# A recommendation network on one core: written-out programs, and the last 128 rows in four blocks with the features stationary in column tiles

## The chip, the core and the metric

One core of a Trainium2 chip runs the kernel. The metric is the device time of one launch in microseconds, lower being better. The kernel before has a median of 154.22 us over 3 runs (152.48 to 154.74). The core's engines are named as in the profile: PE is TensorE (with PEld for its weight loads), ACT is ScalarE, DVE is VectorE, POOL is GpSimd, SP is SyncE; a q behind a name (SPq, POOLq) is that engine's own queue of instructions and DMAs.

## The reference

A batch of 512 rows has 13 dense numbers and 26 indices each. Every index picks a row of 32 floats from a table of its own (12,500 rows for each of 26 features) and one float from a second table. Everything is float32.

```python
emb = emb_tables[f_idx, x_sparse]          # 512 x 26 x 32
lin = lin_tables[f_idx, x_sparse]          # 512 x 26
linear_logit = lin.sum(axis=1)
s = emb.sum(axis=1)
fm_logit = 0.5 * ((s * s).sum(axis=-1) - (emb * emb).sum(axis=(1, 2)))
h = jnp.concatenate([emb.reshape(emb.shape[0], F * D), x_dense], axis=1)   # 512 x 845
h = jax.nn.relu(h @ W0 + b0)               # 1024
h = jax.nn.relu(h @ W1 + b1)               # 512
h = jax.nn.relu(h @ W2 + b2)               # 256
dnn_logit = (h @ Wout + bout)[:, 0]
return jax.nn.sigmoid(linear_logit + fm_logit + dnn_logit)
```

An index outside the table is wrapped and clamped into it, as the reference's indexing does.

## The kernel before, in words

The batch is 16 blocks of 32 rows, in 4 groups of 4 blocks (128 rows, WIDTH). The two tables are joined into one of 33 floats a row. A gather (L185) is one indirect DMA that POOL issues: it brings 128 table rows, one to a partition. Four features of one block (a quad) fill one gather, and the last two features of two blocks (a pair) fill another. A group so has 2 pair gathers and 24 quad gathers (6 quads for each of 4 blocks), 26 in all, and the batch 104. They go slice by slice: the pair slice first (ORDER starts with it), then quads 0 to 5.

DVE transposes each slice by 32x32 pieces (L260, L266) into x_t, so that features lie on the partitions and 128 rows along them; it copies the linear column away and then copies the next group's indices of this slice into group_id (place_ids, L247), after which POOL may gather the slice again. The receiving buffers quad_rows and pair_rows hold one group alone.

PE multiplies in the natural way for this layout: a 128x128 piece of the weights is stationary, the slice with its 128 rows moves (L316). Layer 0 has 7 slices by 8 columns of pieces (56 products), layer 1 has 32 products, layer 2 has 8, and 5 small ones make the sum over features (L359) and the logit (L363 to L370). ACT adds the bias and applies relu (L384) between the layers, squares for the pairwise term (L391) and applies the sigmoid (L399). DVE sums (L276 to L304).

Each engine runs its program once per group in a hardware loop (Fori), with semaphores between the engines; an engine's instructions run in the order written. SP issues the weight loads (L163, L175), each after a wait for an earlier slice's gather, so that they are spread over the first group and the start of the second. At the end SP stores the 512 results (L179).

## Time and profile before

| what | value |
|---|---|
| median of 3 runs | 154.22 us (152.48 to 154.74) |
| span of the profiled execution | 152.2 us |
| PE busy with matmuls, instructions | 108.6 us (71%), 808 |
| DVE busy | 33.5 us (22%) |
| ACT busy | 23.7 us (16%) |
| POOL busy | 98.6 us (65%) |
| mean granted TensorE clock | 0.922 of full |
| moved by DMA | 8.08 MB, 53 GB/s over the span |

The span runs from the first to the last instruction of the profiled execution; the runs' times hold a little more around it, and the median is 2.0 us above this span. Busy shares are averages over the whole span. Issuing DMAs from SP is not counted as busy, whereas POOL's gathers are, since POOL works out their descriptors. Each product of the program is two matmul records and two weight-load records in the trace (404 products, 808 records); the text calls one such half a pass.

### The profile page before, as it was taken

The numbers are of one execution on the slowest core, as the hardware profiler recorded it, in microseconds if no ns is written. First come the engines' busy times: TensorE is split into PE (matmuls) and PEld (weight loads), VectorE is DVE, ScalarE is ACT, GpSimd is POOL, SyncE is SP. The second block draws the span as 40 slices with busy tenths as digits, with TensorE's granted clock in tenths as the row PEclk, the third lists the DMA queues.
The fourth block names the chain that finished last, engine by engine and source line by source line (L and its number), as shares of the span: only waits on it lengthen the run. The fifth ranks groups of instructions, "written<-read, shape, count | busy, mean of one in ns | idle before, by whom it ended". The sixth has DMA issues, their size and how long they took to land.

```text
span 152.2 us, 2252 instructions
## 1 busy us (share of the span) xinstructions
PE 108.6 (71%) x808; PEld 103.1 (68%) x808; DVE 33.5 (22%) x140; ACT 23.7 (16%) x74; POOL 98.6 (65%) x108
## 2 busy tenths in 40 slices
PE   0048557628681699996999993296999947629994
PEld 0047547617671698995998983186998947529993
DVE  2221101110663110112760011106621101116500
ACT  3000000000430033000714000004333000006233
POOL 0577777777777777777777777777777777720000
PEclk9999996995997589999999999959999995996999
DMA  2742355336565611111111111111101111110000
GB/s 43 234 130 61 129 151 151 74 94 155 116 182 113 197 13 13 13 13 13 13 13 13 13 13 13 13 14 14 14 12 12 17 14 14 13 9 0 0 0 1
DMA packets 6614, 8.08 MB, mean 53 GB/s; under 512 B 2425, under 2 KB 4729, under 8 KB 6612
## 3 DMA queue, kind: packets, MB, share of 16 engines
q1 hardware_dynamic: 3284, 6.29, 14.1%
q0 software_dynamic: 3328, 1.76, 9.7%
q8 instruction: 1, 0.02, 0.0%
q14 instruction: 1, 0.01, 0.0%
HBM read 8.05 MB, written 0.00 MB: 53 GB/s over the span
## 4 chain that ended last, share of the span: by engine, by line
POOL 61%; issue 24%; PE 9%; DMA 3%; POOLq 1%; DVE 1%; ACT 0%; ACTq 0%
POOL quad_rows L185 56%; PE ps L316 8%; POOL pair_rows L185 5%; DMA quad_rows<-table,group_id 2%; DMA slot<-slots 1%; POOLq L61 1%; POOLq L209 0%; PE ps_row L367 0%; ACT probs L399 0%; POOLq L196 0%; DVE x_t L266 0%; PE ps_row L363 0%; PE ps_row L370 0%; PE ps L359 0%; DVE group_id L230 0%
## 5 line engine op out<-in xcount | busy, mean ns | idle before, releaser
L185 POOL DMA_INDIRECT quad_rows<-table,group_id x96 | 90.8, 945 | 29.3 <-issue 29.3
L316 PE MATMUL ps<-x_t,w_sb 128*128 128x128 f32 (+1 forms) x448 | 65.8, 314 | 36.5 <-DVE x_t L266 26.8
L316 PEld LDWEIGHTS ps<-x_t,w_sb 128*128 128x128 f32 (+1 forms) x448 | 62.1, 225 | 40.2 <-DVE x_t L266 29.5
L316 PE MATMUL ps<-h,w_sb 128*128 128x128 f32 x320 | 38.8, 284 | 5.0 <-DMA w_sb<-w 5.0
L316 PEld LDWEIGHTS ps<-h,w_sb 128*128 128x128 f32 x320 | 38.2, 200 | 5.4 <-issue 5.4
L384 ACT ACTIVATE h<-ps,col 128x128 f32<-128x128 f32 x56 | 16.6, 372 | 123.3 <-PE ps L316 123.3
L266 DVE STREAM_TRANSPOSE x_t<-quad_rows 128x128 f32<-128x128 f32 x24 | 7.4, 310 | 94.7 <-DMA quad_rows<-table,group_id 94.7
L185 POOL DMA_INDIRECT pair_rows<-table,group_id x8 | 7.7, 960 | 6.4 <-issue 6.4
L297 DVE TENSOR_REDUCE sq_sum<-x_sq 128x128 f32<-128x768 f32 x4 | 6.0, 1491 | 4.6 <-ACT x_sq L392 4.6
L276 DVE TENSOR_REDUCE emb_sum<-x_t 128x128 f32<-128x768 f32 x4 | 6.0, 1492 | 2.4 <-PE ps L316 2.4
L247 DVE COPY group_id<-row_id 128x4 int32 (+1 forms) x28 | 4.7, 168 | 0.0
L391 ACT ACTIVATE x_sq<-x_t 128x768 f32<-128x768 f32 x4 | 3.5, 880 | 0.0
L268 DVE COPY lin<-quad_rows 128x4 f32<-128x4 f32 x24 | 3.1, 131 | 0.0
L260 DVE STREAM_TRANSPOSE x_t<-pair_rows 64x64 f32<-64x64 f32 x8 | 1.9, 238 | 4.4 <-DMA pair_rows<-table,group_id 3.7
L367 PE MATMUL ps_row<-h,col 128*1 128x128 f32 x16 | 2.4, 272 | 0.0
L399 ACT ACTIVATE probs<-ps_row,col 1x128 f32 x4 | 1.4, 358 | 2.9 <-PE ps_row L370 2.9
L367 PEld LDWEIGHTS ps_row<-h,col 128*1 128x1 f32 x16 | 1.3, 82 | 0.4
L359 PE MATMUL ps<-emb_sum,col 128*128 128x128 f32 x8 | 1.5, 275 | 0.0
L370 PE MATMUL ps_row<-s_sq,weight 128*1 128x128 f32 x8 | 1.5, 272 | 0.0
L363 PE MATMUL ps_row<-row_part,weight 128*1 128x128 f32 x8 | 1.5, 270 | 0.0
L404 ACT ACT_TABLE_LOAD x1 | 1.3, 1283 | 0.7 <-PEq L452 0.7
L392 ACT ACTIVATE x_sq<-x_t 64x128 f32<-64x128 f32 x4 | 1.3, 314 | 0.0
(26 smaller groups left out, 14.5 us busy)
## 6 DMA issues: line engine op xcount, KB each, us to landing
w_sb<-w SPq DMA_DIRECT2D x11, 512.0 KB, 3.6
quad_rows<-table,group_id POOLq DMA_INDIRECT x96, 2.5
w_sb<-w SPq DMA_DIRECT2D x1, 308.0 KB
pair_rows<-table,group_id POOLq DMA_INDIRECT x8
slot<-slots SPq DMA_DIRECT2D x1, 78.0 KB, 2.7
col<-columns SPq DMA_DIRECT2D x1, 72.5 KB, 4.0
slot<-slots SPq DMA_DIRECT2D x1, 26.0 KB, 2.2
dense<-dense_t SPq DMA_DIRECT2D x1, 26.0 KB
```

The lines of the kernel that those rows point to most:

```text
L61: with ExitStack() as ctx:
L185: pool.indirect_dma_start(out=dst, out_offset=None, in_=table, in_offset=bass.IndirectOffsetOnAxis(ap=index, axis=0),).then_inc(gathered[s ...
L247: nc.vector.tensor_copy(slice_ids(group_id, k), slice_ids(row_id[:, bass.ds(number * GROUP_IDS, GROUP_IDS)], k)).then_inc(ids_ready[k], 1)
L260: nc.vector.transpose(both[:, :, h, :], pair_rows[h * PAIR:(h + 1) * PAIR, :, 0:D])
L266: nc.vector.transpose(x_t[:, k, :].rearrange("p (n b) -> p n b", b=BLOCK), quad_rows[:, k, :, 0:D]).then_inc(x_ready, 1)
L268: nc.vector.tensor_copy(lin[:, k, :], quad_rows[:, k, :, D]).then_inc(taken, 1)
L276: nc.vector.tensor_reduce(emb_sum[:], x_t[:, 0:QUADS].rearrange("p q b -> p b q"), AX.X, ALU.add).then_inc(sum_step, 1)
L297: nc.vector.tensor_reduce(sq_sum[:], x_sq[:, 0:QUADS].rearrange("p q b -> p b q"), AX.X, ALU.add).then_inc(sum_step, 1)
L316: return nc.tensor.matmul(ps_, w[0:rhs.shape[0], k, m * P:m * P + P], rhs, start=start, stop=stop, skip_group_check=True)
L367: nc.tensor.matmul(logit_row, col[:, WOUT + k:WOUT + k + 1], h3[:, k, :], start=False, stop=False, skip_group_check=True)
L384: nc.scalar.activation(h[:, m, :], ps_, ACT.Relu, bias=col[:, bias_at + m:bias_at + m + 1]).then_inc(ready, 1)
L391: nc.scalar.activation(x_sq[:, 0:QUADS], x_t[:, 0:QUADS], ACT.Square)
```

## The change

The loops are gone: every engine's program is written out, group by group. quad_rows, pair_rows, x_t and the hidden layers are now resident for the whole batch (16 blocks), so that nothing is copied out of the way, no gather waits for a buffer, and POOL reads its indices straight from row_id. The wait of POOL is on the two pieces of the index arithmetic alone. The bias of layer 0 is an extra row of w0 beside a row of ones in x_t, and relu of layer 0 works on two pieces in one instruction. Squares are taken of the gathered rows with an accumulated sum along the row. SP issues all weight loads one behind the other, with no wait; the weights of layer 1 come in 2 loads in place of 4, and two small loads are added (out_weight, bias_row). The results are stored in two pieces.

Three groups of 4 blocks (12 blocks) go as before. The last four blocks (TAILS) go through the layers one at a time. For them the operands of PE change places: the block's features (x_t, 128x32) are stationary and the weights move. An output of 1024, 512 or 256 columns is split into four quarters (quarter, in_quarter), each written to its own 32 partitions of PSUM, which is a column tile of 32 columns of the array. A slice of layer 0 is so four products with 256 moving columns each, layer 1 has 8 slices of four products with 128 moving columns, layer 2 has 4 slices of four with 64; each of layers 1 and 2 has four more products ahead for the bias. After each layer ACT applies relu and DVE transposes the result by 32x32 pieces (h1_t, h2_t) to make it the next stationary operand. The last product with Wout is done by DVE, with an accumulated sum (L373 of the new kernel). PE, DVE and ACT interleave block n+1's layer 0 with block n's later layers.

The diff, cut to what the prediction speaks of:

```diff
-GROUP = 4
...
+GROUPS = [range(0, 4), range(4, 8), range(8, 12)]
+TAILS = range(12, 16)
+QUARTERS = P // BLOCK
...
+        tail_l0 = [ps1[:, n, 0, :] for n in range(2)]
+        tail_l1 = [ps1[:, 2 + n, 0, 0:H2 // QUARTERS] for n in range(2)]
+        tail_l2 = [ps2[:, n, 0, 0:H3 // QUARTERS] for n in range(2)]
+        tail_s = ps3[0:BLOCK, 0, 0:D]
+        tail_row = ps_row[0:1, 0:BLOCK]
...
-            for i, k in enumerate(ORDER[1:]):
-                if i:
-                    before = ORDER[i - 1]
-                    sp.wait_ge(gathered[before], arrived(before, 1))
+            for k in range(QUADS):
                 sp.dma_start(w0_sb[:, k, :], w0[k * P:k * P + P, :]).then_inc(w0_loaded[k], 16)
             w1_rows = w1.rearrange("(m p) n -> p m n", p=P)
-            for piece in range(W1_PIECES):
-                if piece < 2:
-                    before = ORDER[SLICES - 2 + piece]
-                    sp.wait_ge(gathered[before], arrived(before, 1))
-                else:
-                    before = ORDER[piece - 2]
-                    sp.wait_ge(gathered[before], arrived(before, 2))
-                some = slice(piece * M1 // W1_PIECES, (piece + 1) * M1 // W1_PIECES)
-                sp.dma_start(w1_sb[:, some, :], w1_rows[:, some, :]).then_inc(w1_loaded[piece], 16)
+            half = M1 // 2
+            for n in range(2):
+                sp.dma_start(w1_sb[:, n * half:(n + 1) * half, :], w1_rows[:, n * half:(n + 1) * half, :]
+                             ).then_inc(w1_loaded[n], 16)
             sp.dma_start(w2_sb[:], w2.rearrange("(m p) n -> p m n", p=P)).then_inc(w2_loaded, 16)
...
+            for g, blocks in enumerate(GROUPS):
+                if g < 2:
+                    pool.wait_ge(ids_ready, g + 1)
+                for pair in range(blocks[0] // 2, blocks[-1] // 2 + 1):
+                    gather(gathered[g][TAIL_SLICE], pair_rows[:, pair, :], pair_column(g, pair))
+                for q in range(QUADS):
+                    for b in blocks:
+                        gather(gathered[g][q], quad_rows[:, q, b, :], quad_column(g, q, b))
+            for pair in range(TAILS[0] // 2, PAIRS):
+                gather(tail_pairs, pair_rows[:, pair, :], tail_column(0, TAILS[0]) - PAIRS + pair)
+            for n, b in enumerate(TAILS):
+                for q in range(QUADS):
+                    gather(tail_gathered[n][q], quad_rows[:, q, b, :], tail_column(q, b))
...
+            turn_tail(0, range(QUADS))
+            dve.wait_ge(tail_out_loaded, 16)
+            for n in range(len(TAILS)):
+                more = n + 1 < len(TAILS)
+                if more:
+                    turn_tail(n + 1, [0])
+                for part_ in range(2):
+                    dve.wait_ge(r1_ready, 2 * n + part_ + 1)
+                    nc.vector.transpose(h1_t[:, n, part_ * M1 // 2:(part_ + 1) * M1 // 2, :],
+                                        r1[:, n, part_ * P:(part_ + 1) * P].rearrange("p (c i) -> p c i", i=BLOCK)
+                                        ).then_inc(h1_t_ready, 1)
+                if more:
+                    turn_tail(n + 1, [1, 2])
+                sum_tail(n)
+                dve.wait_ge(r2_ready, n + 1)
+                nc.vector.transpose(h2_t[:, n], r2[:, n, :].rearrange("p (c i) -> p c i", i=BLOCK)
+                                    ).then_inc(h2_t_ready, 1)
+                if more:
+                    turn_tail(n + 1, [3])
+                dve.wait_ge(tail_l2_done, n + 1)
+                nc.vector.scalar_tensor_tensor(r3[:, n, :], tail_l2[n % 2], 0.0, out_weight[:], ALU.max, ALU.mult,
+                                               accum_out=dnn[:, n:n + 1]).then_inc(dnn_ready, 1)
+                if more:
+                    turn_tail(n + 1, [4, 5])
...
+            def quarter(weights, j):
+                return weights.rearrange("p (c j i) -> p j c i", j=QUARTERS, i=BLOCK)[:, j]
+            def in_quarter(ps_, j):
+                return ps_[j * BLOCK:(j + 1) * BLOCK, :].rearrange("p (c i) -> p c i", i=BLOCK)
+            def tail_l0_slices(n, places):
+                for i in places:
+                    k = ORDER[i]
+                    rows_ = TAIL if k == TAIL_SLICE else P
+                    pe.wait_ge(tail_x_ready[n], i + 1)
+                    for j in range(QUARTERS):
+                        mm = nc.tensor.matmul(in_quarter(tail_l0[n % 2], j), x_t[0:rows_, k, tail_cols[n]],
+                                              quarter(w0_sb[0:rows_, k, :], j), start=(i == 0), stop=(i == SLICES - 1),
+                                              skip_group_check=True)
+                    if i == SLICES - 1:
+                        mm.then_inc(tail_l0_done, 1)
+            def tail_l1_all(n):
+                for j in range(QUARTERS):
+                    nc.tensor.matmul(in_quarter(tail_l1[n % 2], j), first_one[:], quarter(bias_row[:, 0:H2], j),
+                                     start=True, stop=False, skip_group_check=True)
+                for c in range(M1):
+                    if c % (M1 // 2) == 0:
+                        pe.wait_ge(h1_t_ready, 2 * n + c // (M1 // 2) + 1)
+                    for j in range(QUARTERS):
+                        mm = nc.tensor.matmul(in_quarter(tail_l1[n % 2], j), h1_t[:, n, c, :],
+                                              quarter(w1_sb[:, c, :], j), start=False, stop=(c == M1 - 1),
+                                              skip_group_check=True)
+                mm.then_inc(tail_l1_done, 1)
+            def tail_l2_all(n):
+                for j in range(QUARTERS):
+                    nc.tensor.matmul(in_quarter(tail_l2[n % 2], j), first_one[:], quarter(bias_row[:, H2:], j),
+                                     start=True, stop=False, skip_group_check=True)
+                pe.wait_ge(h2_t_ready, n + 1)
+                for c in range(M2):
+                    for j in range(QUARTERS):
+                        mm = nc.tensor.matmul(in_quarter(tail_l2[n % 2], j), h2_t[:, n, c, :],
+                                              quarter(w2_sb[:, c, :], j), start=False, stop=(c == M2 - 1),
+                                              skip_group_check=True)
+                mm.then_inc(tail_l2_done, 1)
+            def tail_sum(n):
+                pe.wait_ge(tail_emb_ready, n + 1)
+                nc.tensor.matmul(tail_s, col[:, SEL:SEL + BLOCK], emb_sum[:, tail_cols[n]], start=True, stop=True
+                                 ).then_inc(tail_s_done, 1)
+            def tail_logits(n):
+                if n == 0:
+                    pe.wait_ge(probs_ready, len(GROUPS))
+                else:
+                    pe.wait_ge(tail_probs, n)
+                pe.wait_ge(tail_part_full, n + 1)
+                nc.tensor.matmul(tail_row, part[:, TAILS[n]:TAILS[n] + 1], col[:, SEL:SEL + BLOCK],
+                                 start=True, stop=False, skip_group_check=True)
+                pe.wait_ge(tail_s_sq, n + 1)
+                nc.tensor.matmul(tail_row, weight[:, 2:3], s_sq[:, tail_cols[n]], start=False, stop=False,
+                                 skip_group_check=True)
+                pe.wait_ge(dnn_ready, n + 1)
+                nc.tensor.matmul(tail_row, dnn[:, n:n + 1], col[:, SEL:SEL + BLOCK],
+                                 start=False, stop=True, skip_group_check=True).then_inc(tail_logit, 1)
+            pe.wait_ge(one_set, 1)
+            pe.wait_ge(tail_bias_loaded, 16)
+            tail_l0_slices(0, range(SLICES))
+            for n in range(len(TAILS)):
+                more = n + 1 < len(TAILS)
+                if more:
+                    tail_l0_slices(n + 1, [0, 1])
+                tail_l1_all(n)
+                if more:
+                    tail_l0_slices(n + 1, [2, 3])
+                tail_sum(n)
+                tail_l2_all(n)
+                if more:
+                    tail_l0_slices(n + 1, [4])
+                tail_logits(n)
+                if more:
+                    tail_l0_slices(n + 1, [5, 6])
...
+            for n, b in enumerate(TAILS):
+                act.wait_ge(tail_l0_done, n + 1)
+                for part_ in range(2):
+                    half = slice(part_ * P, (part_ + 1) * P)
+                    nc.scalar.activation(r1[:, n, half], tail_l0[n % 2][:, half], ACT.Relu).then_inc(r1_ready, 1)
+                act.wait_ge(tail_x_ready[n], SLICES)
+                if n % 2 == 0:
+                    nc.scalar.activation(pair_squares[:, b // 2, :], pair_rows[:, b // 2, 0:D], ACT.Square,
+                                         accum_out=pair_sq[:, b // 2:b // 2 + 1])
+                nc.scalar.activation(quad_squares[:, b], quad_rows[:, :, b, 0:D], ACT.Square,
+                                     accum_out=quad_sq[:, b:b + 1]).then_inc(tail_squares, 1)
+                act.wait_ge(tail_l1_done, n + 1)
+                nc.scalar.activation(r2[:, n, :], tail_l1[n % 2], ACT.Relu).then_inc(r2_ready, 1)
+                act.wait_ge(zeroed, 3)
+                act.wait_ge(tail_s_done, n + 1)
+                nc.scalar.activation(s_sq[0:BLOCK, tail_cols[n]], tail_s, ACT.Square).then_inc(tail_s_sq, 1)
+                act.wait_ge(tail_logit, n + 1)
+                nc.scalar.activation(probs[:, tail_cols[n]], tail_row, ACT.Sigmoid,
+                                     bias=col[0:1, BOUT:BOUT + 1]).then_inc(tail_probs, 1)
```

On PE the place is the end of the program, behind the third group. Before, one turn of the loop holds a group, and the fourth group is this turn once more. Names: x_t is the transposed slice, w_sb a weight, h a hidden layer, ps a PSUM tile; a width such as 128x128 is the output's partitions by columns.

```order
L316 MATMUL ps<-h,w_sb 128x128 x13
L351 ISA
L316 MATMUL ps<-h,w_sb 128x128 x2
L351 REGISTER_ALU
L316 MATMUL ps<-h,w_sb 128x128 x2
L351 REGISTER_ALU
L316 MATMUL ps<-h,w_sb 128x128 x2
L351 REGISTER_ALU
L316 MATMUL ps<-h,w_sb 128x128 x2
L358 REGISTER_ALU
L359 MATMUL ps<-emb_sum,col 128x128
```

Now the program behind the third group's logit goes on with the first single block (7 slices of four, and then 8 products of the second block), its bias and layer 1, 8 more products of the second block, and so on:

```order
L443 MATMUL ps_row<-h,col 1x128 x2
L465 MATMUL ps<-w_sb,x_t 32x256 x36
L473 MATMUL ps<-bias_row,first_one 32x128 x4
L479 MATMUL ps<-w_sb,h_t 32x128 x32
L465 MATMUL ps<-w_sb,x_t 32x256 x8
L498 MATMUL ps<-emb_sum,col 32x32
L486 MATMUL ps<-bias_row,first_one 32x64 x4
L491 MATMUL ps<-w_sb,h_t 32x64 x16
L465 MATMUL ps<-w_sb,x_t 32x256 x4
L507 MATMUL ps_row<-col,part 1x32
```

The 101 products of the fourth group have become 28 + 36 + 20 + 4 for each of four blocks, 352 in all, none of which has more than 32 stationary columns.

On POOL the whole program of before stands in one turn of its loop, which runs four times:

```order
L209 ISA
L185 DMA pair_rows<-table,group_id 128x33 x2
L185 DMA quad_rows<-table,group_id 128x33 x24
L209 REGISTER_ALU
L209 COMPARE_AND_BRANCH
```

Now it is written out:

```order
L221 DMA pair_rows<-table,row_id 128x33 x2
L221 DMA quad_rows<-table,row_id 128x33 x24
L221 DMA pair_rows<-table,row_id 128x33 x2
L221 DMA quad_rows<-table,row_id 128x33 x24
L221 DMA pair_rows<-table,row_id 128x33 x2
```

The 104 gathers are the same in number and size; only in the last 24 has the order changed, from quad by quad to block by block, so that six gathers complete a block.

## Rows read from the trace of the kernel before

**Rows 1.** The page: span, busy time by engine, PE's clock, chain that ended last.

```profile
span 152.2 us, 2252 instructions
PE 108.6 (71%) x808; PEld 103.1 (68%) x808; DVE 33.5 (22%) x140; ACT 23.7 (16%) x74; POOL 98.6 (65%) x108
...
PEclk9999996995997589999999999959999995996999
...
POOL 61%; issue 24%; PE 9%; DMA 3%; POOLq 1%; DVE 1%; ACT 0%; ACTq 0%
```

**Rows 2.** Timeline, start: start us, us, engine, line, operation, [idle before <- releaser].

```profile
3.45 0.19 DVE L230 TENSOR_TENSOR group_id<-wrapped,slot 128x26 int32<-128x26 f32 x1
...
4.73 1.08 POOL L185 DMA_INDIRECT pair_rows<-table,group_id  x1 [4.28 <-issue]
...
7.36 0.94 POOL L185 DMA_INDIRECT quad_rows<-table,group_id  x1 [0.30 <-issue]
```

**Rows 3.** Timeline, the last group, from its last gather to the store.

```profile
131.49 2.05 PE L316 MATMUL ps<-x_t,w_sb 128*128 128x128 f32 x16 [1.50 <-DVE x_t L266]
...
133.61 0.94 POOL L185 DMA_INDIRECT quad_rows<-table,group_id  x1 [0.30 <-issue]
135.99 0.31 DVE L266 STREAM_TRANSPOSE x_t<-quad_rows 128x128 f32<-128x128 f32 x1 [4.43 <-DMA quad_rows<-table,group_id]
...
136.35 3.68 PE L316 MATMUL ps<-x_t,w_sb 128*128 128x128 f32 x16 [2.81 <-DVE x_t L266]
...
137.50 0.63 ACT L384 ACTIVATE h<-ps,col 128x128 f32<-128x128 f32 x2 [20.80 <-PE ps L316]
...
149.77 0.38 PE L370 MATMUL ps_row<-s_sq,weight 128*1 128x128 f32 x2
150.28 0.36 ACT L399 ACTIVATE probs<-ps_row,col 1x128 f32 x1 [0.71 <-PE ps_row L370]
150.67 0.27 SPq L179 DMA_DIRECT2D out<-probs  x1
```

**Rows 4.** Timeline, the third group's end: its last gather, then PE.

```profile
101.08 0.94 POOL L185 DMA_INDIRECT quad_rows<-table,group_id  x1 [0.30 <-issue]
...
104.04 2.05 PE L316 MATMUL ps<-x_t,w_sb 128*128 128x128 f32 x16 [1.49 <-DVE x_t L266]
105.93 9.10 PE L316 MATMUL ps<-h,w_sb 128*128 128x128 f32 x80
...
115.39 0.60 PE L367 MATMUL ps_row<-h,col 128*1 128x128 f32 x4
115.83 0.38 PE L370 MATMUL ps_row<-s_sq,weight 128*1 128x128 f32 x2
116.23 7.41 PE L316 MATMUL ps<-x_t,w_sb 77*128 77x128 f32 x64
```

**Rows 5.** Groups by form: line, engine, shapes, count | busy us, mean ns | idle before.

```profile
L185 POOL DMA_INDIRECT quad_rows<-table,group_id x96 | 90.8, 945 | 29.3 <-issue 29.3
...
L384 ACT ACTIVATE h<-ps,col 128x128 f32<-128x128 f32 x56 | 16.6, 372 | 123.3 <-PE ps L316 123.3
...
L266 DVE STREAM_TRANSPOSE x_t<-quad_rows 128x128 f32<-128x128 f32 x24 | 7.4, 310 | 94.7 <-DMA quad_rows<-table,group_id 94.7
...
L359 PE MATMUL ps<-emb_sum,col 128*128 128x128 f32 x8 | 1.5, 275 | 0.0
...
L367 PEld LDWEIGHTS ps_row<-h,col 128*1 128x1 f32 x16 | 1.3, 82 | 0.4
...
L359 PEld LDWEIGHTS ps<-emb_sum,col 128*128 128x128 f32 x8 | 1.2, 192 | 0.0
...
L304 DVE SCALAR_TENSOR_TENSOR row_part<-sq_sum,lin_wide 128x128 f32<-128x128 f32 x4 | 1.2, 292 | 0.3 <-DVE sq_sum L300 0.2
```

**Rows 6.** The gathers by their tile quad_rows: from issue to landing.

```profile
DMA to landing us min/median/max: 2.3/2.5/3.7
```

**Rows 7.** Busy time in stretches: us, PE, PEld, DVE, ACT, POOL, PE's clock, DMA, GB/s.

```profile
10.00:41.00 31.00, 19.88 (x110) 18.53 (x110) 3.61 (x19) 0.85 (x4) 23.43 (x25) 0.89 0.43 116
...
104.00:135.00 31.00, 25.23 (x202) 24.09 (x202) 7.53 (x31) 5.47 (x18) 23.24 (x25) 0.94 0.12 14
```

More of the change, by code:

```diff
@@ L22, with pair_column, quad_column, tail_column @@
 BANK = 512
-GROUP = 4
-def deepfm(nc, table, slots, w0, w1, w2, dense_t, columns, out):
+QUADS = 6
+SLICES = QUADS + 1
+TAIL_SLICE = QUADS
+ORDER = [TAIL_SLICE] + list(range(QUADS))
+GROUPS = [range(0, 4), range(4, 8), range(8, 12)]
+TAILS = range(12, 16)
+QUARTERS = P // BLOCK
+def pair_column(group, pair):
+    before = sum(len(g) // 2 * (2 * QUADS + 1) for g in GROUPS[:group])
+    return before + pair - GROUPS[group][0] // 2
+def quad_column(group, quad, block):
+    blocks = GROUPS[group]
+    return pair_column(group, blocks[0] // 2) + len(blocks) // 2 + quad * len(blocks) + block - blocks[0]
+def tail_column(quad, block):
+    first = sum(len(g) // 2 * (2 * QUADS + 1) for g in GROUPS)
+    return first + len(TAILS) // 2 + (block - TAILS[0]) * QUADS + quad
+def deepfm(nc, table, slots, w0, w1, w2, dense_t, columns, tail_bias, tail_out, out):
     rows, ROW = table.shape
@@ L116, in deepfm @@
         w0_loaded = [sem(f"w0_loaded{k}") for k in range(SLICES)]
-        w1_loaded = [sem(f"w1_loaded{k}") for k in range(W1_PIECES)]
+        w1_loaded = [sem(f"w1_loaded{k}") for k in range(2)]
         w2_loaded = sem("w2_loaded")
@@ L152, in _ @@
         def _(sp):
-            for n, some in enumerate((slice(0, GROUP_IDS), slice(GROUP_IDS, GATHERS))):
+            for n, some in enumerate((slice(0, FIRST), slice(FIRST, GATHERS))):
                 sp.dma_start(slot[:, :, some], slots[:, :, some]).then_inc(slot_loaded[n], 16)
-            sp.dma_start(dense[PAIR:TAIL, :], dense_t).then_inc(dense_loaded, 16)
-            sp.dma_start(w0_sb[0:TAIL, QUADS, :], w0[QUADS * P:IN, :]).then_inc(w0_loaded[QUADS], 16)
+            sp.dma_start(x_t[PAIR:TAIL, TAIL_SLICE, :], dense_t).then_inc(dense_loaded, 16)
@@ new lines, in _ @@
+            sp.dma_start(out_weight[:], tail_out).then_inc(tail_out_loaded, 16)
+            sp.wait_ge(zeroed, 3)
+            sp.dma_start(bias_row[0:1, :], tail_bias).then_inc(tail_bias_loaded, 16)
+            whole = out.rearrange("(a b) -> a b", a=1)
+            grouped = TAILS[0] * BLOCK
+            sp.wait_ge(probs_ready, len(GROUPS))
+            sp.dma_start(whole[:, 0:grouped], probs[:, 0:grouped]).then_inc(stored, 16)
+            sp.wait_ge(tail_probs, len(TAILS))
+            sp.dma_start(whole[:, grouped:], probs[:, grouped:]).then_inc(stored, 16)
@@ new lines, in sum_group @@
+                nc.vector.tensor_tensor(wide[:, cols(g)].rearrange("p (n b) -> p n b", b=BLOCK),
+                                        part[:, some].unsqueeze(2).to_broadcast([P, len(blocks), BLOCK]),
+                                        col[:, SEL:SEL + len(blocks) * BLOCK].rearrange("p (n b) -> p n b", b=BLOCK),
+                                        ALU.mult).then_inc(wide_ready, 1)
+            row_ids(0, slice(0, FIRST))
+            row_ids(1, slice(FIRST, GATHERS))
+            nc.vector.memset(bias_row[:], 0.0).then_inc(zeroed, 1)
@@ L363, in multiply_group @@
-                nc.tensor.matmul(logit_row, weight[:, 0:1], row_part[:], start=True, stop=False,
+                        mm = layer(l2_out[m], w2_sb, m, k, h2[:, k, cols(g)],
+                                   start=(k == 0 and m == 0), stop=(k == M2 - 1))
+                mm.then_inc(l2_done, 1)
+                pe.wait_ge(wide_ready, g + 1)
+                nc.tensor.matmul(logit_row, weight[:, 0:1], wide[:, cols(g)], start=True, stop=False,
+                                 skip_group_check=True)
@@ new lines, in square_group @@
+            def square_group(g):
+                blocks = GROUPS[g]
+                for pair in range(blocks[0] // 2, blocks[-1] // 2 + 1):
+                    nc.scalar.activation(pair_squares[:, pair, :], pair_rows[:, pair, 0:D], ACT.Square,
+                                         accum_out=pair_sq[:, pair:pair + 1])
+                for b in blocks:
+                    done = nc.scalar.activation(quad_squares[:, b], quad_rows[:, :, b, 0:D], ACT.Square,
+                                                accum_out=quad_sq[:, b:b + 1])
+                done.then_inc(squares_ready, 1)
```

463 lines of the change are left out of this document (253 added, 210 removed).

## The prediction

> **What bounds the kernel now.** I read the chain that ended last first [rows 1]: POOL holds 61% of it and "issue", the time between two of POOL's gathers, most of the next 24%. The timeline gives the pace: the third gather starts at 7.36 us and the 104th at 133.61, 101 steps of 1.250 us, of which 0.944 is busy and 0.30 the gap [rows 2, 3, 5]. The gap is the same inside a quad and between slices, where POOL also waits and signals, so those waits cost nothing. All other engines keep up. PE is busy for 25.2 of 31 us in the fourth group [rows 7] and idles up to 2.81 us before a slice [rows 3]. Behind the last gather stands a tail of work: it is issued at 133.61, DVE has it at 135.99, PE at 136.35, the sigmoid runs at 150.28 and the store is issued at 150.67 [rows 3], with 1.5 us more to the end of the span. So the span is 4.7 + 129 of gathers + 2.4 of landing + 14.7 of layers for 128 rows + 1.5. Every other engine's work matters only where it lands behind the last gather.
>
> **The change part by part.** *Gathers.* Their number and form stay, so 103 steps of 1.250 us stay. At the start the ids are ready at 3.64 (3.45 + 0.19) and the first gather starts at 4.73 [rows 2]; the seven signals and the loop's entry ahead of it go. The regular gap of 0.30 would allow 3.94, so the gain is between 0 and 0.8 us; I take 0.4. The last gather then starts at 133.2.
>
> *Copies and sums of DVE, merged relu, resident rows.* DVE is at 7.5 of 31 us, ACT at 5.5 [rows 7], and POOL is not waiting for them. Worth 0, hidden under the gathers; if that cover were gone it would be some tenths in the tail.
>
> *Weight loads without waits.* They come sooner and denser. The gathers land 2.3 to 3.7 us after issue [rows 6]; if dense loads lengthened this in the first group, DVE and PE would be late there, but POOL waits for no landing any more, and PE has 6 us of slack a group. Worth 0.
>
> *When PE comes to the single blocks.* The third group's last gather starts at 101.08, and PE starts the next work at 116.23, with no idle time before it [rows 4]. The third group stands as before, 0.4 earlier: 115.8. By then the first single block has arrived (its last gather starts six steps after the two pair gathers, near 110.7, and is with PE 2.7 later). The later blocks follow every 7.5 us (6 gathers).
>
> *The single blocks on PE.* No row shows a product with 32 stationary columns. What the rows give: 80 passes of 128 moving columns take 9.10 us; without the last one's 0.275, 79 steps of 0.1116 us [rows 4, 5]. A pass of 256 columns is then 0.223 and one of 64 is 0.056. A weight load lasts 192 ns with 128 columns and 82 with one [rows 5], 0.87 ns a column, so 32 columns add 0.028 us where loads stand one behind the other. A block has 56 passes of 256 (layer 0), 72 of 128, 40 of 64, and 8 small ones. The unknown is how many of the four column tiles work at once. From below: all four; from above: one at a time. What speaks for four is that passes last 275 ns but start 111.6 apart [rows 4, 5], so that PE already has more than one pass in flight, and that quarters share neither columns nor outputs. I take four, with weight loads one by one:
> layer 0: 56 x 0.223 / 4 = 3.12; layer 1: 72 x 0.028 = 2.02 (72 x 0.1116 / 4 = 2.01, the same); layer 2: 40 x 0.028 = 1.12 (moving alone: 0.56); the small ones 8 x 0.1116 = 0.89. Sum P = 7.15 us a block. The waits between the layers (about 1.05 us each, below) are filled by the next block's layer 0: 16 passes, 0.89 us, and the bias products.
> So the first block's layer 0 ends at 115.8 + 3.1 = 118.9 and the fourth's at 118.9 + 3 x 7.15 = 140.4. The gathers alone would allow 133.2 + 2.74 (133.61 to 136.35 in [rows 3]) + 0.45 = 136.4: PE is 4 us behind them.
>
> *The last block's chain, from the end of its layer 0.* A pass's end to ACT's start: the last one starts 0.11 behind 149.77 and ends at 150.15, ACT at 150.28, 0.13 [rows 3]; with 0.16 for the pass's own trailing part (275 less 111.6 ns) 0.29. ACT's two halves: 0.63 [rows 3]; 0.05 and DVE's transposition 0.31 [rows 3, 5]. The first half is there at 0.29 + 0.37 + 0.05 + 0.31 + 0.05 = 1.07, and 64 passes of layer 1 take 1.8: 2.87. Then 0.29, ACT 0.37, 0.05, DVE 0.31, 0.05: 3.94. Layer 2, 32 passes: 0.9, 4.84. Then 0.29, DVE's product with Wout (at most the 0.292 of [rows 5]), 0.05, two passes 0.38, 0.13, the sigmoid 0.36: 6.34. Before, this stretch with 128 rows took 14.7 us from 135.99.
>
> *Sum.* 140.4 + 6.3 + 1.5 = 148.2 us of span in place of 152.2: 4.0 less. The median lies 2.0 above the span, so 154.2 - 4.0 = 150.2 us. About 2% (3.1 us) is what a measurement of this kernel can tell from no change; the forecast is just beyond.
>
> The Trainium skill speaks for the change on one page: TensorEngine Tiling (Array Packing), "Performance Considerations", says that where the moving side has 32 columns one may swap the operands and tile the columns by four. By its factor of up to 4 the sum would be the one above; no row here shows it.
>
> **The rivals.** *A. Two tiles at once.* A float32 product is two passes into the same tile, one behind the other in the program. If passes start strictly in program order and the second waits until the first has streamed, the next tile's first pass overlaps only with this one's second. Then each product costs one pass: layer 0 28 x 0.223 = 6.25, layer 1 36 x 0.1116 = 4.02, layer 2 20 x 0.056 = 1.12, small 0.89: P = 12.3. Layer 0 of the first block ends at 122.0, of the fourth at 158.9; the chain grows by 1.8 in layer 1 to 8.1; with 1.5 the span is 168.5, the median 170.5, slower by 11%. It decides once P is above 8.5 (118.9 + 3P + 7.8 = 152.2). For it speaks that every row shows a pass starting only when the one before has streamed (0.1116 apart); against it, that all these share their columns. The Trainium skill, TensorE: Matmul & The Clock Gate, "Part 3: Packing small matmuls", states that matmuls are FIFO in start and end; by that rule rival A would hold.
>
> *B. The front of PE is the limit.* At full overlap a pass of layer 1 starts every 28 ns, whereas no row has passes closer than 109 ns ((0.60 - 0.27) / 3, with one-column weights, [rows 4]). At 50 ns a pass, P = 3.12 + 3.6 + 2.0 + 0.89 = 9.6; the fourth layer 0 ends at 147.7, the chain is 8.4 long, the span 157.6, the median 159.6: slower by 3.5%. At 38 ns P is 8.3 and the time about that of before.
>
> *C. The tiles don't overlap at all*, and the change doesn't do what it says: P = 12.5 + 8.0 + 2.2 + 0.9 = 23.6, layer 0 ends at 199.1, the chain is 12.5, the median 215 us. For it speaks only that the trace holds no overlap of passes beyond their trailing part.
>
> *D. PE overlaps better than I think* (layer 2 at 0.56, small passes at a quarter of their price, 0.22): P = 5.9, PE catches up with the gathers, layer 0 ends at 136.7 and the span is 144.5, the median 146.5. That is the floor, since the gathers allow 136.4.
>
> **How the numbers follow.** Forecast together with D (P up to 7.6): 0.50, nearly all of it faster by over 2% (the bound, 151.1 us, is at P = 7.45): 0.45. Between (P from 7.6 to 9.9, with B): 0.16, of which 0.11 within 2% and 0.05 slower. A: 0.27. C: 0.05. Something hidden that stops POOL, such as gathers held up by dense weight loads: 0.02. Faster 0.45, same 0.15, slower 0.40. The likeliest case's own range is 146.5 to 151.5. The whole range must reach to A: 146 to 172; it leaves out C and a little beyond.
>
> **What the profile would show.** POOL: 104 gathers 1.25 us apart, the first near 4.3, the last near 133.2. PE: first product of 256 moving columns near 115.8. Layer 0 of a block (a slice of 8 passes) in 0.45 us for four tiles, 0.89 for two, 1.8 for one: this row alone decides between the forecast, A and C. Passes of layer 1 about 28 ns apart; B is seen if layer 1's are 50 apart while layer 0's still fit. The fourth block's layer 0 ends at 140.4 with no idle time of PE before DVE's rows. Wrong would also be a granted clock at half in that stretch: 16 passes took 3.68 us there and 2.05 at full clock [rows 3], which doubles P's moving terms; the clock fell in the last group after 2.81 us of idle time, and PE here is without such a gap until the last chain.

## The result and the profile after

The changed kernel takes 146.37 us (median of 4 runs, 144.99 to 147.39) against 153.38 for the kernel before beside it: the ratio is 0.949, interval 0.940 to 0.958, 5% faster. Some executions of either kernel run in a slower state; the ratios, here and below, go by the fast ones alone and so are not the quotients of the medians. The forecast was 150.2 us against 154.2, a gain of 4.0 us (2.6%); the measured one is 7.0. The direction and the mechanism were right and the time lies in the stated range, but just below the 146.5 to 151.5 of the likeliest case, and the size was missed by almost a factor of two: the price of a block on PE is that of rival D.

The page of the changed kernel (the same parts as in [rows 1], and the queue that fetches instructions):

```profile
span 144.3 us, 3047 instructions
...
PE 105.7 (73%) x1310; PEld 96.6 (67%) x1310; DVE 28.6 (20%) x134; ACT 25.2 (17%) x106; POOL 98.6 (68%) x108
...
PEclk9999999998579999995999999869779999999999
...
q8 instruction: 10, 0.16, 0.4%
```

POOL is as busy as before, and so is PE (105.7 against 108.6 us), although it has 1310 passes in place of 808. The span is 7.9 us shorter. The timeline of the changed kernel, with the same columns as [rows 2 to 4]: the first gather, the last, and PE from the third group's last slice.

```profile
4.01 1.08 POOL L221 DMA_INDIRECT pair_rows<-table,row_id  x1 [3.56 <-DVE row_id L258]
...
132.80 0.95 POOL L221 DMA_INDIRECT quad_rows<-table,row_id  x1 [0.30 <-issue]
```

```profile
103.12 3.57 PE L381 MATMUL ps<-x_t,w_sb 128*128 128x128 f32 x16 [2.83 <-DVE x_t L270]
106.53 7.31 PE L381 MATMUL ps<-h,w_sb 128*128 128x128 f32 x64
...
116.68 4.16 PE L465 MATMUL ps<-w_sb,x_t 78*32 78x256 f32 x72
120.60 0.46 PE L473 MATMUL ps<-bias_row,first_one 128*32 128x128 f32 x8
120.81 1.99 PE L479 MATMUL ps<-w_sb,h_t 128*32 128x128 f32 x64
122.56 1.11 PE L465 MATMUL ps<-w_sb,x_t 128*32 128x256 f32 x16
123.50 0.19 PE L498 MATMUL ps<-emb_sum,col 128*32 128x32 f32 x1
123.51 0.26 PE L486 MATMUL ps<-bias_row,first_one 128*32 128x64 f32 x3
123.53 0.20 PE L498 MATMUL ps<-emb_sum,col 128*32 128x32 f32 x1
123.56 0.28 PE L486 MATMUL ps<-bias_row,first_one 128*32 128x64 f32 x5
123.64 0.64 PE L491 MATMUL ps<-w_sb,h_t 128*32 128x64 f32 x32
124.09 0.63 PE L465 MATMUL ps<-w_sb,x_t 128*32 128x256 f32 x8
124.56 0.22 PE L507 MATMUL ps_row<-col,part 128*1 128x32 f32 x2
124.62 0.22 PE L510 MATMUL ps_row<-s_sq,weight 128*1 128x32 f32 x2
124.69 0.22 PE L513 MATMUL ps_row<-col,dnn 128*1 128x32 f32 x2
...
126.57 0.40 PE L473 MATMUL ps<-bias_row,first_one 128*32 128x128 f32 x8
...
132.60 0.40 PE L473 MATMUL ps<-bias_row,first_one 128*32 128x128 f32 x8
```

Read by starts: 72 passes of 256 moving columns in 3.92 us (116.68 to 120.60) are 0.054 us each, a quarter of 0.223. Layer 1's 64 passes take 1.75 (120.81 to 122.56), 0.027 each, a quarter of 0.1116. Layer 2's 32 take 0.45 (123.64 to 124.09), 0.014 each, a quarter of 0.056. The four tiles overlap fully in all three layers. From one block's L473 to the next's: 5.97 and 6.03 us a block.

Four rows around 123.5 show how. The product of L498 has two passes, both to the first tile, and L486 stands behind it in the program. Yet three passes of L486 start (123.51) before the second pass of L498 does (123.53): while that pass waits for its tile, PE starts later ones whose tiles are free.

### The profile page after: what moved, and what is told of

The parts are those of the page before. It is cut to its first block, busy times and chain, and to the rows that moved or that the text cites. A ratio compares the mean times of both kernels' runs of the same rounds, so it can differ in the third digit from the quotient of the medians.

```text
span 144.3 us, 3047 instructions
## 1 busy us (share of the span) xinstructions
PE 105.7 (73%) x1310; PEld 96.6 (67%) x1310; DVE 28.6 (20%) x134; ACT 25.2 (17%) x106; POOL 98.6 (68%) x108
## 4 chain that ended last, share of the span: by engine, by line
POOL 50%; PE 26%; issue 17%; DMA 3%; DVE 1%; ACT 1%; DVEq 0%
POOL quad_rows L221 46%; PE ps L381 9%; PE ps L465 9%; PE ps L479 5%; POOL pair_rows L221 4%; DMA quad_rows<-table,row_id 2%; DMA slot<-slots 2%; PE ps L491 1%; PE ps L473 0%; PE ps_row L513 0%; PE ps_row L443 0%; PE ps L486 0%; DVE h_t L368 0%; DVE h_t L361 0%; DVE x_t L270 0%
## 5 line engine op out<-in xcount | busy, mean ns | idle before, releaser
L221 POOL DMA_INDIRECT quad_rows<-table,row_id x96 | 90.7, 944 | 29.2 <-issue 29.2
L381 PE MATMUL ps<-x_t,w_sb 128*128 128x128 f32 (+1 forms) x336 | 51.0, 320 | 35.3 <-DVE x_t L270 22.3
L381 PEld LDWEIGHTS ps<-x_t,w_sb 128*128 128x128 f32 (+1 forms) x336 | 48.2, 231 | 38.0 <-issue 23.9
L381 PE MATMUL ps<-h,w_sb 128*128 128x128 f32 x240 | 27.8, 275 | 0.0
L381 PEld LDWEIGHTS ps<-h,w_sb 128*128 128x128 f32 x240 | 27.3, 192 | 0.0
L465 PE MATMUL ps<-w_sb,x_t 128*32 128x256 f32 (+1 forms) x224 | 14.2, 381 | 0.0
L465 PEld LDWEIGHTS ps<-w_sb,x_t 128*32 128x32 f32 (+1 forms) x224 | 7.9, 110 | 2.1
L479 PE MATMUL ps<-w_sb,h_t 128*32 128x128 f32 x256 | 7.8, 273 | 0.5 <-DVE h_t L361 0.5
L479 PEld LDWEIGHTS ps<-w_sb,h_t 128*32 128x32 f32 x256 | 7.0, 110 | 0.8 <-DVE h_t L361 0.8
L556 ACT ACTIVATE h<-ps,col 128x128 f32<-128x128 f32 x12 | 3.8, 364 | 13.0 <-PE ps L381 13.0
L491 PEld LDWEIGHTS ps<-w_sb,h_t 128*32 128x32 f32 x128 | 2.1, 110 | 0.7 <-DVE h_t L368 0.7
L562 ACT ACTIVATE h<-ps,col 128x128 f32<-128x128 f32 x6 | 1.9, 364 | 3.6 <-PE ps L381 3.6
```

The costliest lines, as they stand in the source:

```text
L221: pool.indirect_dma_start(out=dst, out_offset=None, in_=table, in_offset=bass.IndirectOffsetOnAxis(ap=row_id[:, at:at + 1], axis=0),).then ...
L381: return nc.tensor.matmul(ps_, w[0:rhs.shape[0], k, m * P:m * P + P], rhs, start=start, stop=stop, skip_group_check=True)
L465: mm = nc.tensor.matmul(in_quarter(tail_l0[n % 2], j), x_t[0:rows_, k, tail_cols[n]], quarter(w0_sb[0:rows_, k, :], j), start=(i == 0), st ...
L479: mm = nc.tensor.matmul(in_quarter(tail_l1[n % 2], j), h1_t[:, n, c, :], quarter(w1_sb[:, c, :], j), start=False, stop=(c == M1 - 1), skip ...
L491: mm = nc.tensor.matmul(in_quarter(tail_l2[n % 2], j), h2_t[:, n, c, :], quarter(w2_sb[:, c, :], j), start=False, stop=(c == M2 - 1), skip ...
L556: nc.scalar.activation(h2[:, m, cols(g)], ps2[:, m // 2, m % 2, 0:width], ACT.Relu, bias=col[:, B1 + m:B1 + m + 1]).then_inc(h2_ready, 1)
```

## The experiments

**The changed kernel once more**, as the reference of the first series.

> The changed kernel once more, as the reference of this series. Both theories expect the ratio of the first measurement, 0.949 (0.940 to 0.958), a span near 144.3 us, the last gather starting at 132.8 and the fourth block's layer 0 starting its last two slices near 136.7.

146.44 us (145.41 to 147.61), ratio 0.959 (0.951 to 0.968). The span of its profiled execution is 143.5. PE's first single block starts at 115.14 here and not at 116.68, since the third group's last slice ran at full clock (granted clock 1.00 from 103.10 to 105.00 us; in the profile above it is 0.52, the lower of the two levels, from 103.12 to 106.50):

```profile
103.11 2.05 PE L381 MATMUL ps<-x_t,w_sb 128*128 128x128 f32 x16 [1.08 <-DVE x_t L270]
...
115.14 4.16 PE L465 MATMUL ps<-w_sb,x_t 78*32 78x256 f32 x72
```

**Without the single blocks.**

```diff
-GROUPS = [range(0, 4), range(4, 8), range(8, 12)]
-TAILS = range(12, 16)
+GROUPS = [range(0, 4), range(4, 8), range(8, 12), range(12, 16)]
+TAILS = range(16, 16)
...
```

The rest of the edit takes out what only single blocks need.

> The single blocks are undone: the last four blocks are a fourth group of 128 rows, all else of the change stays (written-out programs, resident rows, loads without waits). Theory 1, the gain is the short stretch behind the last gather: that stretch is again as long as before, 18.6 us from the last gather's start (133.61 to 152.2), so the span is 132.8 + 18.6 = 151.4, perhaps 0.3 less through the merged relu: ratio 0.995. Theory 2, a good part of the gain is in the written-out programs and resident rows (fewer waits, fewer copies, merged relu): span 148 or less, ratio 0.975 or less.

151.76 us, ratio 0.992 (0.987 to 0.998); the span of the profiled execution is 149.9. That is 1.5 less than theory 1's 151.4, and the clock accounts for it: the last slice took 2.05 us, where the profile of before has 3.68 at half clock [rows 3].

```profile
132.69 0.94 POOL L219 DMA_INDIRECT quad_rows<-table,row_id  x1 [0.30 <-issue]
135.18 0.31 DVE L266 STREAM_TRANSPOSE x_t<-quad_rows 128x128 f32<-128x128 f32 x1 [4.71 <-DMA quad_rows<-table,row_id]
...
135.55 2.05 PE L373 MATMUL ps<-x_t,w_sb 128*128 128x128 f32 x16 [1.38 <-DVE x_t L266]
```

So the written-out programs, resident rows, merged relu and unpaced loads together bring 0.8%, of which the earlier first gather (4.01 against 4.73) is 0.7 us. The rest of the 5%, 5.3 us between the medians of this series, belongs to the single blocks.

**The swap without the tiles.**

```diff
...
-                return ps_[j * BLOCK:(j + 1) * BLOCK, :].rearrange("p (c i) -> p c i", i=BLOCK)
+                return ps_[0:BLOCK, :].rearrange("p (c i) -> p c i", i=BLOCK)
```

The rest of the edit: DVE sets the accumulators to zero at the start, and PE waits for it. Of each hidden layer only one quarter is left, so the kernel does the same work but not the reference's.

> The swap of operands without the tiling: in the single blocks all four quarters are written to the same 32 partitions of PSUM, one over the other, so that three quarters of each hidden layer's columns are lost (the work and its order are the same). Theory 1, the gain of the single blocks comes from four tiles at once and this is rival C: a block costs 12.2 + 7.8 + 2.2 us and more, PE ends near 205, the span is 200 to 215. Theory 2, PE gains from 32 stationary columns anyway (cheap weight loads): a block stays below 12 us, the span below 170.

212.92 us (one run), span 211.1. Rival C had 213.1 for the span. Passes to one tile follow each other at the pace of the moving columns, however cheap the load of 32 stationary columns:

```profile
198.01 1.04 PE L477 MATMUL ps<-bias_row,first_one 128*32 128x128 f32 x8
198.89 7.17 PE L483 MATMUL ps<-w_sb,h_t 128*32 128x128 f32 x64
```

The 64 passes take 7.0 us, 0.11 each, four times the 1.75 above. A block takes 22.4 us (from L473's counterpart L477 at 134.19 to 156.61) where rival C had 23.6; PE came to the single blocks 2.8 us later than forecast (118.64), so part of the agreement of the spans is luck. Without four tiles at once there is no gain: the swap alone costs about 60 us. No run has 32 rows moving past weights of 128 columns, so that the short last stretch needs the swap at all is not shown.

**The order of the tiles.**

```diff
-                for c in range(M2):
-                    for j in range(QUARTERS):
+                for j in range(QUARTERS):
+                    for c in range(M2):
```

and the same in layers 0 and 1, with the waits of a stretch ahead of it.

> Only the order of PE's products in the single blocks changes: within a stretch, all slices of one quarter (one column tile), then all of the next, instead of the four quarters slice by slice. So 4 (layer 0) to 8 passes in a row go to the same tile. Theory 1, every tile has a queue of its own as deep as is needed: nothing changes, ratio 0.949, layer 1's 64 passes in 1.75 us. Theory 2, PE looks ahead past a waiting pass for a little only (in the changed kernel two passes of one product stand in a row and four tiles still run at once): tiles overlap only where one tile's run meets the next's, and layer 1's 64 passes take between 3.5 and 6.4 us (two tiles at once; 0.109 us a pass less 6 overlaps), a block 12 to 17 us in place of 6.0, the span 165 to 185.

164.71 us, ratio 1.079 (1.069 to 1.088), span 162.9: slower than the kernel before. The span is just below theory 2's range, and the price of a block, 8.9 us, lies below its 12 to 17, because only some stretches lose their overlap. PE in the second block:

```profile
134.34 1.98 PE L465 MATMUL ps<-w_sb,x_t 128*32 128x256 f32 x32
136.09 0.44 PE L473 MATMUL ps<-bias_row,first_one 128*32 128x128 f32 x8
136.31 3.98 PE L478 MATMUL ps<-w_sb,h_t 128*32 128x128 f32 x61
140.02 0.43 PE L465 MATMUL ps<-w_sb,x_t 128*32 128x256 f32 x3
140.12 0.38 PE L478 MATMUL ps<-w_sb,h_t 128*32 128x128 f32 x2
```

Layer 0, where 4 passes in a row go to one tile, keeps its full overlap (32 passes in 1.75 us, 0.055 each). Layer 1, with 8 in a row, takes 3.7 us for 61 passes, 0.061 each: two tiles at once. Three passes of the next block's layer 0 (140.02), which stand behind layer 1 in the program, start before layer 1's last three. The first block's layer 0 has 14 in a row; the row of its first 69 passes lasts 9.98 us, where 72 took 4.16 in the changed kernel. So a waiting pass doesn't hold up what is behind it, as long as not too many wait: the full overlap is lost somewhere between 4 and 8 passes in a row to one tile. Theory 1 (no limit) falls. So does rival A's premise, that passes start strictly in program order, which the rows at 123.5 us of the changed kernel contradict as well.

**What a pass costs.**

```diff
-                for j in range(QUARTERS):
+                for j in list(range(QUARTERS)) * 8:
```

> The changed kernel with the four bias products of layer 2 in a single block repeated seven times more (each repetition starts the sum anew, so that the result stays): 28 products, 56 passes of 64 moving columns a block, in four column tiles. If PE is what the last block waits for, its layer 0 ends later by three times their price. By the forecast's price of 0.028 us a pass (weight loads one by one) that is 1.57 us a block and 4.7 in all: span 149.0, ratio 0.98. By the price read from the changed kernel's trace (32 passes of layer 2 in 0.45 us, 0.014 each) it is 0.78 a block and 2.4 in all: span 146.5, ratio 0.965. If the gathers alone set the end, nothing moves until the block takes more than 7.5 us: span 144.3.

148.93 us (four runs: 147.56, 147.73, 150.13, 150.32, too far apart to price a pass by). In the profiled execution (span 145.5) PE comes to the single blocks at 115.19, so it stands against the 143.5 of the repetition:

```profile
135.62 0.26 PE L486 MATMUL ps<-bias_row,first_one 128*32 128x64 f32 x3
135.64 0.20 PE L498 MATMUL ps<-emb_sum,col 128*32 128x32 f32 x1
135.68 1.06 PE L486 MATMUL ps<-bias_row,first_one 128*32 128x64 f32 x61
136.54 0.64 PE L491 MATMUL ps<-w_sb,h_t 128*32 128x64 f32 x32
```

The 64 bias passes take 0.92 us (135.62 to 136.54); in the repetition the 8 take 0.14 (133.83 to 133.97). That is 0.78 us for 56 passes more, 0.014 each. Whole blocks take 6.91 and 6.77 us against 6.07 and 5.87. The end of the fourth layer 0 moves by less than three times that, from 136.84 to 138.57, since the last block of the repetition waited for its gather and not for PE; with 0.24 more in the last chain, where such passes stand too, that is the 2.0 us of the span. The forecast's 0.028 is refuted: the records of weight loads last 110 ns each here and overlap, those to different tiles included.

**Eight single blocks.**

```diff
-GROUPS = [range(0, 4), range(4, 8), range(8, 12)]
-TAILS = range(12, 16)
+GROUPS = [range(0, 4), range(4, 8)]
+TAILS = range(8, 16)
```

> Eight blocks go singly behind two groups. The four blocks of the changed kernel find PE late: it comes to them at 116.7 though the first is there at 113, and it is with the fourth at 136.7 where the gathers would allow about 136.0. Theory 1, PE's 6.0 us a block are below the gathers' 7.5, so with eight blocks it has caught up long before the end and the fourth quarter's last slices run as soon as they land: the last gather's start stays at 132.8, layer 0 ends near 136.0 instead of 137.7, the span is 142.6, ratio 0.938. Theory 2, the end is no longer set by PE's arrears but by DVE's order (the last transpositions stand behind a product of the block before) or by the clock, which falls when PE waits between blocks: the span stays at 144.3 or rises.

145.32 us (145.18 to 145.41), ratio 0.949 (0.942 to 0.956), a median 0.8% under the changed kernel's in the same series, which is within the noise. Theory 1 is right that PE has caught up: it waits 0.75 us for the last slice. But that slice is with DVE only at 136.19, 3.5 us after its gather was issued at 132.67; the fourth group of no_tail needed 2.5 (132.69 to 135.18). The span stays at 143.6 in place of 142.6. DMA work of this kernel from 133 to 135 us:

```profile
q0 software_dynamic: 62, 0.03, 15.1%
q8 instruction: 1, 0.02, 4.4%
q14 instruction: 1, 0.01, 1.0%
...
quad_rows<-table,row_id POOLq DMA_INDIRECT x1, 3.5
```

One packet of q8, an instruction queue (1 packet in the kernel before, 10 in the changed one), is there: 4.4% of 16 DMA engines for 2 us are 1.4 us on one engine. The next two runs test whether it delays the last gather.

**The fetch moved by half a packet.** On top of the eight single blocks:

```diff
...
             pe.wait_ge(weight_set, 3)
+            for _ in range(32):
+                nc.tensor.matmul(ps_row[:, 0:1], col[:, SEL:SEL + P], col[:, SEL:SEL + 1], start=True, stop=True,
+                                 skip_group_check=True)
```

> The kernel with eight single blocks, and 32 small products (one moving column, output not read) ahead of PE's first group, where PE waits anyway. They do no work; they move everything behind them in PE's written-out program by 128 instructions. In eight_single a 16 KB packet of the instruction queue started at 133.6 us, stayed 1.4 us on its DMA engine, and the last gather (132.67) reached DVE only at 136.19, 3.5 us later, where the fourth group of no_tail had its last gather after 2.5 us. Theory 1, the fetch of PE's program holds up the gather's packets on that DMA engine: the fetches come about 2 us sooner or later against the gathers, the last gather is with DVE near 135.2, the span is 142.6 and the ratio 0.7% under eight_single's 0.949. Theory 2, the longer landing belongs to a gather that is waited for alone: nothing changes, span 143.6.

The same stretch has no packet of q8 now, and the last gather lands after 2.4 us. DVE has it at 135.06, the span is 142.5:

```profile
q0 software_dynamic: 64, 0.03, 17.1%
q14 instruction: 1, 0.01, 1.0%
...
quad_rows<-table,row_id POOLq DMA_INDIRECT x1, 2.4
```

**And by a whole packet.** The same edit with 64.

> The same with 64 small products, 256 instructions, which is about one whole 16 KB packet. Theory 1 expects the fetches at the places of eight_single again: a packet of the instruction queue between 133 and 135, the last gather with DVE near 136.2, span 143.6. Theory 2 expects 143.6 here too, so that only both runs together tell them apart. If the 32 extra products themselves cost time, this run shows it doubled.

The packet is back (q8, 3.6%), the landing takes 3.1 us, DVE has the slice at 136.07, the span is 143.5. So all three profiled executions go by theory 1. In the time it hardly shows: 145.16 us (ratio 0.948, 0.943 to 0.953) against 145.24 (0.948, 0.943 to 0.953). The spans of the six runs are 142.5 to 143.6 (mean 143.0) with 32 products and 143.1 to 143.7 (mean 143.4) with 64. The forecast of 0.7% less time with 32 products failed: that the fetch can be steered by such an edit is not shown.

That the packet holds up the gather can be read more sharply. The packet ends at 135.14 us in the profile of eight single blocks, 135.00 with 64 products, 134.95 in the second run of eight single blocks, and 135.06 and 134.58 in two of the changed kernel (again, again2). DVE starts on the last slice at 136.19, 136.07, 136.00, 136.12 and 135.63: each time 1.05 to 1.08 us behind the packet's end. Where no such packet is under way at the end of the gather (before, no_tail, 32 products), DVE starts 0.33 to 0.39 us behind the end of the gather's own last packet.

**Keeping PE at work in the third group.**

```diff
+                    if g == 2 and i == 4:
+                        pe.wait_ge(probs_ready, 2)
+                    if g == 2 and i >= 4:
+                        for _ in range(6):
+                            nc.tensor.matmul(ps_row[:, P:2 * P], col[:, SEL:SEL + P], col[:, SEL:SEL + P],
+                                             start=True, stop=True, skip_group_check=True)
                     pe.wait_ge(x_ready, g * SLICES + i + 1)
```

> The changed kernel with 6 idle products (12 passes, 1.3 us at full clock, output not read) ahead of PE's wait for each of the third group's last three slices. In the changed kernel's profile PE stood idle for 2.83 us there, the last slice ran at half clock (16 passes in 3.57 us) and PE came to the single blocks at 116.7; in the profile of its repetition the slice ran at full clock (2.05 us), PE came at 115.1, and the span was 143.5 instead of 144.3. Theory 1, PE's arrival at the single blocks decides with the gathers and the clock decides over the arrival: with PE kept at work the last slice always takes 2.05 us, arrival near 115.1, spans of all runs within 0.5 us of 143.5, ratio 0.5 to 1% under that of again2. Theory 2, the spread of the changed kernel (144.99 to 147.61) has another cause, such as the landing of gathers: the spread stays.

144.52 us (144.34 to 144.67), ratio 0.945 (0.939 to 0.951). The spans of the six runs lie between 142.5 and 142.9: as close together as theory 1 has them, but up to 1.0 us below its 143.5.

```profile
103.15 2.05 PE L381 MATMUL ps<-x_t,w_sb 128*128 128x128 f32 x16 [1.51 <-DVE x_t L270]
...
115.19 4.16 PE L471 MATMUL ps<-w_sb,x_t 78*32 78x256 f32 x72
```

The clock does not explain the lower level. In the repetition's profile the slice took 2.05 us as well and PE came at 115.14, yet its span was 143.5 and this one is 142.7. The edit adds instructions, and the fetches lie elsewhere: the packet of q8 that in the repetition lasted from 134.09 to 135.06 lies at 132.41 to 133.72 here, and the fourth layer 0 ends at 136.04 in place of 136.84. So a part of this gain is probably the fetch's. No run holds the fetches in place while it keeps PE at work.

**The changed kernel and eight single blocks beside it.**

> The changed kernel again, for the comparison within one call. Ratio 0.949 to 0.959, spans between 143.1 and 145.8.

145.53 us (144.59 to 147.42), ratio 0.951 (0.943 to 0.959), spans 142.8 to 145.6.

> Eight single blocks again, as the version that may beat both kernels. If PE's arrival is what the fourth of four blocks waits for, eight blocks remove both the arrears and the spread: spans from 143.3 to 143.7, time 145.2 to 145.4, ratio to before 0.6 to 1% under again2's. Otherwise it equals again2.

145.04 us (144.51 to 145.48), ratio 0.948 (0.942 to 0.954), spans 142.7 to 143.7. Against the changed kernel's ratio beside it, the idle products bring 0.7% and eight blocks 0.3%, both within the intervals. The spread is smaller with the idle products: 0.4 us in the spans, against 1.6 in the changed kernel even without its longest run. That fits theory 1 of that run; that the longer executions are those with a slice at half clock is seen in the profiled ones alone. The kernel with the idle products has the lowest median here.

## Why the prediction was right and wrong

**Right.** What bounds the kernel: 104 gathers 1.250 us apart, before and after; the last one at 132.80 (forecast 133.2). The written-out programs and resident rows are worth nearly nothing beyond the first gather (0.7 us, forecast 0.4; 0.8% in all). Four tiles at once, chosen over rivals A and C: 0.054 us for a pass of 256 columns was forecast as 0.0558. One tile alone comes near rival C's number. PE's arrival at 115.8: 116.7 in the profile of the result and 115.1 in the next, the two sides of the clock in one slice.

**Wrong, the step "PE on the single blocks".** P was 7.15 us and is 6.0. Two terms of the sum were mis-sized. Layer 2 was set at 40 x 0.028 = 1.12, with weight loads one behind the other; its passes are 0.014 apart, 0.56 in all, since weight loads overlap too. The 8 small passes were set at the price of a full 128-column pass, 0.89; with 32 moving columns they take about 0.03 each (124.56, 124.62, 124.69), 0.25 in all. Together 1.2 us a block. Over three blocks with the first one's 3.0 this brings PE to the end of the fourth layer 0 at 137.6 in place of 140.4, although it arrived 0.9 later. The prediction named both lower values, as rival D, and took the upper ones, although no row before had a short moving side. A price proportional to the moving columns, which it used for layers 0 and 1, should have been carried through.

Rival D came true in these two prices, P 5.9 against 6.0. That its span of 144.5 fits the 144.3 is in part luck: it had PE catch up with the gathers and end layer 0 at 136.7, whereas in the profile of the result PE has no idle time before the fourth block's last passes and ends it at 137.6; a chain shorter than D's made up for it.

**Wrong, the last block's chain.** 6.34 us were forecast, 5.16 measured. The changed kernel's timeline, from the end of the fourth layer 0:

```profile
137.60 0.40 PE L473 MATMUL ps<-bias_row,first_one 128*32 128x128 f32 x8
137.85 0.45 ACT L578 ACTIVATE r<-ps 128x128 f32<-128x128 f32 x2 [0.71 <-PE ps L465]
...
138.52 1.96 PE L479 MATMUL ps<-w_sb,h_t 128*32 128x128 f32 x64 [0.52 <-DVE h_t L361]
...
141.22 0.65 PE L491 MATMUL ps<-w_sb,h_t 128*32 128x64 f32 x32 [0.59 <-DVE h_t L368]
...
142.48 0.28 ACT L591 ACTIVATE probs<-ps_row,col 1x32 f32<-1x32 f32 x1 [1.60 <-PE ps_row L513]
```

To layer 1's start 0.92 (forecast 1.07), from there to layer 2's 2.70 (2.87), and from there to the sigmoid's end 1.54 (2.40). The last stretch has most of the error, and 0.45 of it is layer 2's price again; most of the rest is 32 columns at the price of 128, in the last product (0.22 for 0.38) and in the sigmoid (0.28 for 0.36, and started 0.1 sooner). In the first two it is ACT: I took 0.37 from the row of a relu with a bias column; the relu without one, which the single blocks use since their bias comes through PE, is shorter; no run tests the bias column by itself. Groups by form of the changed kernel, with columns as in [rows 5]:

```profile
L556 ACT ACTIVATE h<-ps,col 128x128 f32<-128x128 f32 x12 | 3.8, 364 | 13.0 <-PE ps L381 13.0
...
L578 ACT ACTIVATE r<-ps 128x128 f32<-128x128 f32 x8 | 1.8, 274 | 4.9 <-PE ps L465 4.9
```

With the chain 1.2 us shorter and PE 2.8 sooner, 148.2 becomes 144.2; the span was 144.3.

**Not foreseen.** Once PE keeps up, the last gather's landing counts to the tenth, and it took 3.4 to 3.5 us in two profiled executions (DVE at 136.12 in the repetition) instead of the 2.4 of [rows 3]. The prediction had costed the written-out program at nothing without a word on where its instructions come from; the fetch is up to 1 us of the end. In the profile of the result it isn't: the last gather landed in 2.4 us, ahead of the packet (135.01), and PE was late anyway.

## What to carry to other kernels

Where the last data arrive late and the work behind them is a chain of layers, cut the last batch small, and pay for it with column tiles: 32 rows stationary in four tiles cost PE 6.0 us, little more than a quarter of the 22.5 that 128 rows moving cost (202 passes at 0.1116), and the stretch from the last slice on DVE to the store shrinks from 14.7 us (135.99 to 150.67) to 5.9 (136.12 to 142.03 in the repetition). Interleave the tiles finely in program order: up to 4 passes in a row to one tile cost nothing here, 8 halved the overlap. For a new shape price every term from a rate per moving column and keep the upper bound for the range; summing upper bounds gave away three of the seven us.

## What the runs showed of the hardware

- A float32 product is two passes to the same tile, and four such pairs in a row still run four tiles at once: 64 passes of 128 moving columns in 1.75 us. Passes start out of program order past one whose tile is busy (L486 at 123.51 before L498's second pass at 123.53): with 4 in a row to a tile nothing is lost, with 8 two tiles run at once (0.061 us a pass against 0.027). The Trainium skill, TensorE: Matmul & The Clock Gate, "Part 3: Packing small matmuls", has matmuls as strictly FIFO in start; these rows contradict it, and the full overlap seen here would not come about by that rule.
- Weight loads of 32 columns into different tiles overlap: a load's record lasts 110 ns, and passes of 64 moving columns follow at 0.014 us, loads included. To one tile alone they follow at 0.056 (one_tile, layer 2).
- An instruction-queue packet of 16 KB lasts 0.9 to 1.5 us. The last gather, when its end meets one, is with DVE 1.05 to 1.08 us behind the packet's end: 2.8 to 3.5 us after its start against 2.4 to 2.5 without.
- After 2.83 us of idle time PE ran its next slice at a granted clock of 0.52 (16 passes in 3.57 us), after 1.08 us at 1.00 (2.05 us); with small idle products in the gaps it stayed at 1.00 from 94 to 105 us.
